# Local attention: normalising padded pixels in place, two pixel buffers, grouped softmax sums, and five value products moved to GpSimd

### What does this kernel compute?

```python
def _L1_conv_ref(x, w_out, b_out):              # 8 heads of 8 channels, 5 x 5 neighbours, zero padding
    patches = extract_patches(x)                # 25 shifted copies of the padded x
    p = patches.reshape(N, NHEADS, hdim, K2, H, W)
    q = x.reshape(N, NHEADS, hdim, 1, H, W)
    scores = (p * q).sum(axis=2, keepdims=True) # 25 score maps a head
    att = jax.nn.softmax(scores, axis=3)
    out = (p * att).sum(axis=3).reshape(N, D, H, W)
    return jnp.einsum('ndhw,od->nohw', out, w_out) + b_out[None, :, None, None]

x = x + _L0_conv_ref(_gn(x), ...)               # the result is called x1 in the kernel
x = x + _L1_conv_ref(_gn(x), w_out, b_out)
```

### What was edited?

- x1 is also stored with zero columns and rows (rows of 60 instead of 56), one store per unit of the window attention, into DRAM that was filled with zeros before. Loads bring padded strips straight into the working buffers, and ScalarE normalises them in place. The raw buffers are gone.
- The score pixels have four half buffers instead of two, so that those of one head ahead are in place. Half of the loads of heads 0 and 1 are issued once the first five image pairs of x1 are stored.
- Products of scores are 56 columns wide instead of up to 58, so each fits one PSUM bank; the borders of the mirrored maps are cleared by four small ScalarE operations a head. Their order starts with the largest shifts. Where dx is -1 the two operands are swapped.
- The 25 maps are no longer summed one by one for the softmax denominator: 5 groups of 16 small matmuls (four maps each), one eviction by ScalarE, four folding matmuls, and 5 full matmuls instead of 25.
- GpSimd takes 5 of the 50 value products of each head but the last (17 instead of 18 in the last). The reciprocal stands 9 products before the end of VectorE's list of a head, instead of 3 of 50.

```diff
-TILE = CH * (GR + R) * (W + R)
-HALF_PLANE = [(0, 0), (0, 1), (0, 2)] + [(dy, dx) for dy in (1, 2) for dx in range(-2, 3)]
+TILE = CH * (GR + R) * W
+HALF_PLANE = [(dy, dx) for dy in (2, 1) for dx in range(-2, 3)] + [(0, 2), (0, 1), (0, 0)]
...
-RECIPROCAL_AT = 47
+RECIPROCAL_AT = 9
 SCALE_AT = [1, 3]
-SHARE_AT = [9, 17]
-POOL_SHARE = [[range(0), range(0)]] * (LH - 1) + [[range(16, NK), range(16, NK)]]
+SHARE_AT = [[9, 13], [18, 21, 24]]
+POOL_SHARE = [[(16, 18), (17, 21, 22)]] * (LH - 1) + [[range(18, NK), range(15, NK)]]
...
-        raw = [room(CH * RAW) for _ in range(2)]
-        xs_halves = room(2 * GROUPS * HALO).rearrange("p (a g h w) -> p a g h w", a=2, g=GROUPS, h=HR)
+        xs_halves = [room(GROUPS * HALO).rearrange("p (g h w) -> p g h w", g=GROUPS, h=HR) for _ in range(4)]
...
+            def widen_x1(u):
+                sp.wait_ge(added, u + 1)
+                bp, row = u // NI, u % NI
+                src = xs[:, bp, :].rearrange("p (a i w) -> p a i w", i=NI, w=W)[:, :, row]
+                dst = x1_wide[:, bp].rearrange("p (a i) w -> p a i w", i=NI)[:, :, row, R:R + W]
+                sp.dma_start(dst, src).then_inc(x1_widened[bp > BP // 2], 16)
...
-            for bp in range(BP - 1):
+            for bp in range(BP // 2 + 1):
+                for u in range(bp * NI, (bp + 1) * NI):
+                    widen_x1(u)
                 store_x1(bp)
...
+            for j in range(2):
+                for a in range(2):
+                    for g in GROUP_ORDER[:EARLY]:
+                        load_for_scores(j, a, g, xs_early)
...
+            sp.wait_ge(x1_widened[1], 16 * NI * (BP // 2 - 1))
+            for j in range(2):
+                for a in range(2):
+                    for g in GROUP_ORDER[EARLY:]:
+                        load_for_scores(j, a, g, xs_loaded)
+                if j == 0:
+                    store_x1(BP - 1)
...
-                    i = nc.scalar.activation(dst[:, piece, :, R:R + W], buf[:, piece], ACT.Identity, bias=bias, scale=scale)
+                    pixels = X[:, n, :, R:R + W]
+                    i = nc.scalar.activation(pixels, pixels, ACT.Identity, bias=bias, scale=scale)
...
+            def place_parts(j):
+                act.wait_ge(parts_summed, j + 1)
+                if j:
+                    act.wait_ge(out_scaled, 2 * j)
+                nc.scalar.activation(lden_of_rows, PS[:, 4:8, 0:PIX], ACT.Copy).then_inc(parts_placed, 1)
...
+            def add_four_maps(j, q):
+
+                pe.wait_ge(lexp_done, SUB_PARTS * j + (4 * q + 3) // KS + 1)
+                if q == 0 and j:
+                    pe.wait_ge(evicted, 2 * j)
+                for i in range(GROUPS):
+                    for c in range(CH):
+                        src, dst = slice(i * GROUP, (i + 1) * GROUP), slice(c * GROUP, (c + 1) * GROUP)
+                        mm = nc.tensor.matmul(PS[dst, 4 + i, 0:PIX], ident[src, src], sc[j % 2][src, 4 * q + c, :],
+                                              start=q == 0, stop=q == QUADS - 1)
+                if q == QUADS - 1:
+                    mm.then_inc(parts_summed, 1)
+
+            def fold_parts(j):
+                pe.wait_ge(parts_placed, j + 1)
+                pe.wait_ge(lsub_done, SUB_PARTS * (j + 1))
+                for i in range(GROUPS):
+                    nc.tensor.matmul(PS[i * GROUP:(i + 1) * GROUP, 1, 0:PIX], fold, lden_of_rows[:, i],
+                                     start=True, stop=False)
...
-                if done == 0 and (j or half):
-                    pe.wait_ge(evicted, 2 * j + half)
+                if done == 0 and half:
+                    pe.wait_ge(evicted, 2 * j + 1)
+                elif done == 0:
+                    pe.wait_ge(parts_placed, j + 1)
```

More of the change, by code:

```diff
@@ L71, in slot_of, with mirrored_columns @@
     return (dy + R) * KS + dx + R
[L74 to L87, removed]
+def mirrored_columns(dx):
+    return max(0, dx), max(0, -dx), W - abs(dx)
 S_TILES = len(HALF_PLANE)
-UNITS_OF = [(t, s) for t, (dy, dx) in enumerate(HALF_PLANE) for s in range(len(segments(*region(dy, dx)[1::2])))]
-S_UNITS = len(UNITS_OF)
 GROUPS = 4
@@ L95, with t_dy @@
 STORES = 16 * GROUPS * CH
-ROOM = 50800
+CONSTS, ROOM = 2300, 50904
+ROW = W + 2 * R
+LINE = R * ROW + BP * H * ROW
+ZEROS = LINE // 12
+STRIP = GR * ROW
 SPREADS = 16 * GROUPS * GROUPS
 MAX_PARTS, SUB_PARTS = 4, KS
+QUADS = 5
 S_RING, V_RING = 3, 3
 W_BANKS = 2
-RECIPROCAL_AT = 47
+RECIPROCAL_AT = 9
 SCALE_AT = [1, 3]
-SHARE_AT = [9, 17]
-POOL_SHARE = [[range(0), range(0)]] * (LH - 1) + [[range(16, NK), range(16, NK)]]
+SHARE_AT = [[9, 13], [18, 21, 24]]
+POOL_SHARE = [[(16, 18), (17, 21, 22)]] * (LH - 1) + [[range(18, NK), range(15, NK)]]
 LATE = (LH - 1, 1)
 def shape_of(t):
-    _, rows, _, cols = region(*HALF_PLANE[t])
-    return rows, cols
+    return GR + HALF_PLANE[t][0], W
+def t_dy(t):
+    return HALF_PLANE[t][0]
 def vector_order():
@@ L130, in pool_order @@
         if j == LH:
-            order += own[0][:2] + [("scale", j - 2, 0), ("scale", j - 2, 1)] + own[0][2:] + own[1] + [("scale", LH - 1, 0)]
+            order += [("scale", j - 2, 0), ("scale", j - 2, 1)] + own[0] + own[1] + [("scale", LH - 1, 0)]
             break
@@ L137, in pool_order @@
             for half in range(2):
[L138 to L141, removed]
+                if n in SHARE_AT[half]:
+                    order.append(own[half][SHARE_AT[half].index(n)])
     return order
@@ L149, with s_buf @@
 V_AT = {step: n for n, step in enumerate(V_ORDER)}
[L150 to L168, removed]
+AT_FIRST = [("s", 0, 0), ("s", 0, 1), ("s", 1, 0), ("s", 1, 1), ("v", 0, 0), ("v", 0, 1)]
+LATER = [("s", j, a) for j in range(2, LH) for a in range(2)] + [("v", j, a) for j in range(1, LH) for a in range(2)]
+GROUP_ORDER = [0, 2, 1, 3]
+EARLY = len(GROUP_ORDER) // 2
+def s_buf(j, a):
+    return 2 * (j % 2) + a
 def merge_orders():
+    SUM_LAG = 1.5
+    TOTAL = 0.8
+    LOADING, FIRST_LOADS = 40.0, {("s", 0): 0.0, ("s", 1): 32.0, ("v", 0): 48.0}
     TIMES = {"max": 4.6, "sub": 2.25, "reciprocal": 2.65}
@@ L217, in merge_orders @@
             add("act", ("evict", j, half), 1.6, summed + [("scale", j - 1, half) if j else None], 0.1)
[L218 to L221, removed]
+            add("pool", ("scale", j, half), 3.0, [("evict", j, half), ("reciprocal", j)], 5.0)
@@ new lines, in merge_orders @@
+        for q in range(QUADS):
+            add("pe", ("quad", j, q), 1.0, [("exp", j, (4 * q + 3) // KS), ("quad", j, q - 1) if q else None,
+                                           ("evict", j - 1, 1) if j else None])
+        add("act", ("parts", j), 1.6, [("quad", j, QUADS - 1), ("scale", j - 1, 1) if j else None])
+        add("pe", ("fold", j), 1.0, [("parts", j), ("sub", j, SUB_PARTS - 1)])
+        for k in range(4 * QUADS, NK):
+            add("pe", ("total", j, k), TOTAL, [("exp", j, k // KS), ("total", j, k - 1) if k > 4 * QUADS else ("fold", j)])
@@ L222, in merge_orders @@
+        cleared = [("total", j - 2, NK - 1)] if j >= 2 else []
+        if j >= 2:
+            cleared += [("weight", n) for n, v in enumerate(V_ORDER) if v[1] == j - 2][-1:]
+            cleared += [s for s in RING_ORDER if s[:2] == ("value", j - 2)][-1:]
+        add("act", ("borders", j), 1.0, cleared)
+        for t in range(S_TILES):
             rows, cols = shape_of(t)
-            lo, hi = segments(rows, cols)[s]
-            last = s == len(segments(rows, cols)) - 1
-            before = ("copy", j, u - 1) if u else ("copy", j - 1, S_UNITS - 1) if j else None
+            before = ("copy", j, t - 1) if t else ("copy", j - 1, S_TILES - 1) if j else None
@@ L226, in merge_orders @@
             for a in range(2):
[L227 to L241, removed]
+                n = RING_AT[("score", j, t, a)]
@@ L242, in merge_orders @@
+                add("pe", ("sum", ("score", j, t, a)), 0.2 + 1.67e-3 * rows * cols,
+                    [("score", j, t, a), before, ("sum", RING_ORDER[n - 1]) if n else None], SUM_LAG if j else 0.1)
+            add("act", ("copy", j, t), (1 if HALF_PLANE[t] == (0, 0) else 2) * 0.5,
+                [("sum", ("score", j, t, 1)), ("borders", j)], 0.4 if j else 0.1)
     for j in range(LH):
         for half in range(2):
-            before = ("evict", j, 0) if half else ("evict", j - 1, 1) if j else None
+            before = ("evict", j, 0) if half else ("parts", j)
@@ L281, in merge_orders @@
         orders[eng].append(step)
-    sync = [(end[("pixels",) + LOADS[free_raw(n)] + (GROUPS - 1,)], ("load", n)) for n in range(SLOTS_AT_FIRST, len(LOADS))]
+    sync = []
+    for kind, j, a in LATER:
+        free = [("score", j - 2, S_TILES - 1, a)] if kind == "s" else [s for s in V_ORDER + RING_ORDER if s[:3] == ("value", j - 1, a)]
+        sync.append((max(end[s] for s in free), ("load", kind, j, a)))
     sync += [(end[("reciprocal", j)], ("spread", j)) for j in range(LH)]
@@ L286, in merge_orders @@
```

(106 more changed lines are left out.)

187 lines of the change are left out of this document (79 added, 108 removed).

### What does the profiler show before the change?

The page is one execution under the profiler, slowest core; times in us unless marked ns, Lnnn a source line. Parts: engine busy times, 40 slices in busy tenths (PEclk is TensorE's granted clock), DMA queues, the critical chain, the costliest instruction groups (busy, mean ns, idle before and its releaser), DMA issues.

```text
span 1960.4 us, 53519 instructions
## 1 busy us (share of the span) xinstructions
PE 1557.5 (79%) x21545; PEld 789.1 (40%) x21545; DVE 1627.2 (83%) x2105; ACT 1044.7 (53%) x1927; POOL 1162.3 (59%) x843
## 2 busy tenths in 40 slices
PE   5889999999999999244986949859598595994935
PEld 3667777777777777100221212212122121221413
DVE  5987777777777777479999999899999999999724
ACT  3566677766777666234455554554645545444200
POOL 4434544444545445004869969698796987964800
PEclk9999999999999999675997969969799697996968
DMA  6000000000000000422014140141401404005069
GB/s 266 1 1 33 4 29 33 0 33 0 33 0 33 0 41 14 115 52 52 2 45 112 29 114 16 43 113 28 111 20 43 113 25 113 21 14 223 23 231 401
DMA packets 46596, 126.42 MB, mean 64 GB/s; under 512 B 12644, under 2 KB 24932, under 8 KB 41316
## 3 DMA queue, kind: packets, MB, share of 16 engines
q1 hardware_dynamic: 46436, 124.04, 20.5%
HBM read 79.04 MB, written 38.54 MB: 60 GB/s over the span
## 4 chain that ended last, share of the span: by engine, by line
PE 51%; DVE 28%; issue 10%; ACT 5%; SPq 2%; DMA 1%; DVEq 1%; POOLq 0%; POOL 0%; ACTq 0%
PE PS L1380 11%; PE PS L1267 8%; DVE PS L1140 7%; PE PS L1357 7%; DVE arena L1159 6%; PE PS L1255 6%; PE PS L1343 5%; PE PS L1221 4%; PE PS L1246 3%; DVE consts L1101 3%; DVE arena L1148 2%; PE PS L1400 2%; DVE arena L1053 2%; DVE arena L1134 2%; PE PS L1225 2%
## 5 line engine op out<-in xcount | busy, mean ns | idle before, releaser
L777 POOL TENSOR_TENSOR arena<-arena 128x1856 f32<-128x1856 f32 (+8 forms) x182 | 670.8, 3726 | 237.5 <-ACT arena L911 188.5
L1159 DVE TENSOR_TENSOR arena<-arena,PS 128x1568 f32<-128x1568 f32 x382 | 658.9, 1781 | 26.8 <-PE PS L1380 25.2
L1343 PE MATMUL PS<-arena,consts 128*32 128x285 f32 (+10 forms) x2176 | 252.6, 540 | 197.8 <-POOL arena L777 128.0
L1380 PE MATMUL PS<-arena,consts 32*32 32x392 f32 x12800 | 385.3, 511 | 22.8 <-DVE arena L1159 22.3
L735 POOL TENSOR_TENSOR arena<-arena,consts 128x196 f32<-128x196 f32 x512 | 294.2, 609 | 161.5 <-ACT arena L825 157.0
L953 ACT ACTIVATE PS<-arena 128x392 f32<-128x392 f32 x382 | 190.9, 501 | 344.2 <-DVE arena L1159 342.3
L1267 PE MATMUL PS<-arena 128*128 128x96 f32 x2048 | 265.7, 273 | 3.1 <-ACT arena L838 1.6
L1267 PEld LDWEIGHTS PS<-arena 128*128 128x128 f32 x2048 | 249.9, 192 | 5.3 <-issue 3.5
L1357 PE MATMUL PS<-arena,consts 128*128 128x392 f32 x400 | 193.2, 578 | 52.2 <-DVE arena L1148 52.2
L742 POOL TENSOR_TENSOR arena<-arena 128x392 f32 (+1 forms) x64 | 78.6, 1228 | 255.2 <-DVE arena L1080 255.2
L1343 PEld LDWEIGHTS PS<-arena,consts 128*32 128x32 f32 x2176 | 50.3, 115 | 396.0 <-issue 182.2
(11 more groups left out here) (97 smaller groups left out, 1663.1 us busy)
## 6 DMA issues: line engine op xcount, KB each, us to landing
arena<-x_dram SPq DMA_DIRECT2D x32, 616.0 KB, 7.5
arena<-x_dram SPq DMA_DIRECT2D x240, 77.0 KB, 2.0
arena<-in_x_dram SPq DMA_DIRECT2D x8, 1568.0 KB, 14.7
x_dram<-arena SPq DMA_DIRECT2D x8, 1568.0 KB, 5.2
attn_dram<-arena SPq DMA_DIRECT2D x256, 49.0 KB, 1.9
arena<-x_dram SPq DMA_DIRECT2D x8, 1568.0 KB, 17.6
arena<-attn_dram SPq DMA_DIRECT2D x8, 1568.0 KB, 17.6
out_dram<-arena SPq DMA_DIRECT2D x8, 1568.0 KB, 24.7
```

Of the source, the lines that this page charges most:

```text
L777: nc.gpsimd.tensor_tensor(tile, x_part, by, ALU.mult).then_inc(pool_tile, 1)
L1159: nc.vector.tensor_tensor(by_channel(v_tiles[n % V_RING]), shifted_values(half, k), over_channels(PS[:, 2 + n % W_BANKS, 0:PIX]), ALU.mult ...
L1343: mm = nc.tensor.matmul(PS[g * GROUP:(g + 1) * GROUP, 0, 0:(hi - lo) * cols], fold, tile[:, (g * rows + lo) * cols:(g * rows + hi) * cols] ...
L1380: mm = nc.tensor.matmul(PS[dst, 4 + i, 0:PIX], ident[src, src], tile[src, c * PIX:(c + 1) * PIX], start=done == 0, stop=done == NK - 1)
```

### What were the times without the change?

| | before |
|---|---|
| median of 3 runs | 1964.77 us (1962.65 to 1965.63) |
| profiled execution, its own time | 1962.19 us |
| its span | 1960.4 us |
| busy VectorE / TensorE / GpSimd / ScalarE | 1627.2 / 1557.5 / 1162.3 / 1044.7 us |
| mean granted clock of TensorE | 0.897 |
| window attention, until about | 798 us |
| local attention, from its first product to its last normalisation | 844 to 1870 us |

### What did the forecast say?

The prediction took VectorE to set the pace before and GpSimd after, at 119 to 120 us a head. Savings of 28 us at the seam, 32 in the heads and 7 at the end make 67: 1898 us, range 1866 to 1930.

### Faster or slower?

The edit saved 5.9% of the run time.

| | before | after |
|---|---|---|
| median | 1963.72 us (4 runs, 1962.65 to 1965.63) | 1848.45 us (4 runs, 1845.85 to 1849.48) |
| ratio after / before | | 0.941 (95% interval 0.9394 to 0.9426) |
| profiled execution's span | 1960.4 us | 1847.3 us |
| busy VectorE / TensorE / GpSimd | 1627.2 / 1557.5 / 1162.3 us | 1566.1 / 1470.4 / 1230.4 us |

The change makes the kernel 115 us faster. The prediction of 1898 us, with a range of 1866 to 1930 us, asked for 67 us and was too cautious.

What follows compares the result with a forecast made beforehand.

Steps and rivals of the forecast that it cites:

- VectorE sets the pace before: Local attention before the change: seven heads take 123 us each, of which VectorE is busy for about 117.
- The seam: Window to local attention: pixels loaded early bring the first head's maximum from 901 to about 873 us, 28 us saved.
- Five products are 8.6 us of VectorE's work a head: Within a head: five value products fewer, at 1.72 us each, bring VectorE down to 109 us, plus some 5 of waits.
- GpSimd becomes the limit: Local attention after the change: with the pixel waits gone, GpSimd sets the head period, about 119 to 120 us.
- GpSimd at 119 to 120 us a head: Head period after the change: six at 119.5 us, one at some 112; 829 instead of 861 us, 32 us saved.
- 116 us of work and 3 us of waits: GpSimd per head: 95 us of scores, 7 of scaling, 16 of moved products, less one or two; some 3 of waits.
- give back one or two: GpSimd's score products: being narrower, they were to take one or two us a head off its work.
- Waits for ring tiles: GpSimd, each head: some 3 us standing still for buffers that hold products until TensorE has summed them.
- The first period, without scaling: First of the seven head periods, where GpSimd has no scaling to do: some 112 us.
- The end: Behind the last head: earlier reciprocal hides most of an 8.9 us spread wait, one more product costs 1.7; 7 us saved.
- The shorter denominator sums on TensorE are off the path: TensorE's softmax denominators: shortening them was to save nothing directly, apart from shorter waits for ring tiles.
- a fixed order on TensorE and ScalarE that no longer fits: Risk in the local attention: with GpSimd's new products, head period about 134 us, about 1984 us in all; slower: chance 0.04.

### Why was the prediction right in direction and too small?

The kernel went from 1963.7 to 1848.5 us, 115 us less; 1898 us, 67 us less, was forecast.

**Main cause.** The pipeline of one head of the local attention became shorter, 112.5 instead of 123.0 us, seven times: 73.5 of the 113 us between the spans. VectorE's work a head fell from 117.6 to 108.7 us, because five value products moved to GpSimd, and neither of the other engines held it at the old period. TensorE's busy time fell from 98 to 85 us, by the shorter denominator sums (24.65 us a head before, 11.6 after). GpSimd had 102.7 us of work and about 20 us of waits a head; with the moved products, and the swapped operands that made its products shorter, it works for 112 us with hardly a wait. Three parts were each taken back alone from the changed kernel (the order on the engines is then made anew):

- With the five value products back on VectorE, and the short DMAs of the reciprocal ahead of the pixel loads as in the changed kernel, it took 1905.6 us: the products are worth 57 us.
- With the denominators again by full matmuls it took 1933.2 us, and 1926.6 us with these placed earlier: without grouped sums 78 to 85 us are lost.
- With the operand swap for dx = -1 left out it took 1873.2 us: the swap is worth 25 us.

These numbers overlap and add up to more than the gain: what one part is worth depends on the others being there. The five products alone, added to the kernel before, made it 2062.2 us, 99 us slower; GpSimd then waited 8 us a head for pixels and 9 for ring tiles (the buffers that hold products until TensorE has summed them). The padded pixels in place and the two more score buffers were not taken back, so what they are worth by themselves is not shown.

**VectorE sets the pace before: right, but not the whole.** It was busy for about 117 of 123 us. TensorE, which the prediction passed over, was busy for 96 to 98 us of a head as well. In the chain of work that ended last, from 1023 to 1762 us, TensorE's sums hold 45.5% and VectorE's instructions 33%.

**The seam, 28 us forecast: right in size, in part by luck.** The first maximum starts 26.1 us earlier. But the first half of the pixels was forecast to be ready at about 815 us, and the first product starts at 822.4 us: the window attention ends 3 us later, and from its first normalisation to the first product it is 9.3 us instead of 5. From the first product to the first maximum it then takes 52.9 us instead of 57.7, which the forecast did not have. The two errors nearly cancel.

**Five products are 8.6 us of VectorE's work a head: right.** Its work in a head fell from 117.6 to 108.7 us, and with the products put back alone the period grew by 7.9 us (112.5 to 120.3).

**GpSimd becomes the limit: right in kind.** It is busy for 669.5 of the 675 us from 985 to 1660 us, its products and scalings hold 80% of the chain there, and making its work 3.9 us longer by undoing the swap made the period 3.3 us longer.

**GpSimd at 119 to 120 us a head: the step that failed.** The six periods with scaling took 113.1 us each, 112 of them work. The sum had 116 us of work and 3 us of waits.
- Narrower products were said to "give back one or two". The 26 score products came down by about 4.5 us (670.8 us busy for 182 before, 639.4 after: 26 of each are 95.8 and 91.3 us). The swap, which the sum left out, is most of it: undoing it lengthened them by 2.8 us a head. The 1.7 us that are left for the narrower products are as forecast. Before, products with dx = -1 took 4.16 us where dx = +1 took 3.46, at the same 1824 elements, so the term could have been read from that trace.
- The value products took 3.0 us instead of 3.3, 1.5 us a head. They were priced by the last head of before, where those with dx = -1 were not swapped; two of the five now moved are swapped, and undoing that made the five 1.1 us longer.
- Waits for ring tiles came to about 0.5 us a head, not 3.

Together (3 + 1.5 + 2.5 = 7) these cover the 6.4 us a head by which 119.5 was too long. The first period, without scaling, was 3 us shorter than forecast as well. The seven heads saved 73.5 instead of 32 us, which is 41 of the 48 us that the forecast fell short.

**The end, 7 us forecast: 8.6.** The wait of 8.9 us in front of the last normalisation was for the spread of the reciprocal; now it is 2.1 us, for a value sum. VectorE's waits from the last maximum on fell from 18.4 to 9.5 us in all. Another 4.9 us lie behind the last normalisation, where none were forecast. For 2.9 of them the reason is seen: GpSimd's last scaling is done by 1760.7 us, 0.6 us after VectorE has begun its normalisation, and the stores start; before, both waited for the same spread and the stores started 3.5 us behind it. The rest is not explained.

**"The shorter denominator sums on TensorE are off the path": wrong.** With the full sums TensorE again needs 24.5 us a head for them instead of 11.6, its busy time is 97.4 of 123 us, and VectorE stops for 0.9 us whenever a value sum, a full sum and a score sum meet. The prediction had no price for TensorE at all. Its mean busy share, some 79%, looks harmless; but while VectorE makes a product every 1.74 us, the value sum takes 0.87 us of that and a full sum 0.86, and nothing is left for a score sum of 1 us. The grouped form does 20 maps in 6.1 us, where 20 of the 25 full sums take about 20 us (an estimate from the 24.65 us of the 25), three times as long. This does not explain the miss in size, since the forecast assumed that TensorE would not limit, and with the grouped sums it does not; but without them the forecast time would not have been reached.

The Trainium skill's page "TensorE: Matmul & The Clock Gate", section "Measured speedup vs the span model", gives a measured speedup of 10.6 for packing 16 tiles of 32 x 32. The trace agrees that such small matmuls run beside one another: the 32 records of a value sum took 0.94 us together, where one record has 0.50 us. The ratio of three worked out above is another one, against full 128 x 128 matmuls.

The prediction named, as the way to a slower kernel, a fixed order on TensorE and ScalarE that no longer fits. That did not strike here. A relative of it was seen: with the products back on VectorE, the order of one spread and two loads in the DMA queue alone made 26 us (1931.7 or 1905.6 us).

### What carries over to other kernels?

When work is moved to an engine with slack, price it by the shapes, shifts and operand order of the very instructions that move, and count each engine's work per period: the new period is at least the largest of these sums. It can be longer where the fixed orders make engines wait for one another: with the full denominator sums placed early it was 122 us at 110, 97 and 113 us of work on VectorE, TensorE and GpSimd. The parts of such a change can't be judged one at a time. For TensorE compare what it must do between two products of its feeder with the time between these products, not its share of the whole. Where a kernel's engines run in fixed orders, the order of the DMA queue is one of them: put the short transfer that another engine waits for ahead of the long ones that are a head early.

### What did the runs show of the hardware that had not been expected?

GpSimd's time for a product of two SBUF operands depends on how they are shifted against each other, and on which operand is which. Before, at 1824 elements, one product took 4.16 us with dx = -1 and 3.46 us with dx = +1, and one of 1792 elements with dx = 0 and dy = 1 took 4.12 us:

```profile
1189.33 4.16 POOL L777 TENSOR_TENSOR arena<-arena 128x1824 f32<-128x1824 f32 x1
...
1193.44 4.12 POOL L777 TENSOR_TENSOR arena<-arena 128x1792 f32<-128x1792 f32 x1
...
1201.57 3.46 POOL L777 TENSOR_TENSOR arena<-arena 128x1824 f32<-128x1824 f32 x1
```

The order itself makes the difference. The same product with dx = -1 and dy = 1, in the changed kernel with only the swap undone, and then with the swap:

```profile
1272.35 4.10 POOL L774 TENSOR_TENSOR arena<-arena 128x1792 f32<-128x1792 f32 x1
```

```profile
1263.47 3.44 POOL L776 TENSOR_TENSOR arena<-arena 128x1792 f32<-128x1792 f32 x1
```

At 2016 elements (dy = 2) it is 4.5 us and 3.8 us. Over all shifts of the two shapes, undoing the swap raised the means from 3545 to 3672 ns and from 3949 to 4099 ns.

The Trainium skill's "GPSIMD Engine Reference", section "3.1 Elementwise — side-by-side cycle accounting", states 2.6 cycles an element and 4497 ns for a two-operand add of 2048 float32 elements. This case's 2016-element products average 3949 ns and lie between 3.8 and 4.6 us by shift, so one figure an element does not hold for them, and the measured numbers decide. The page's ratio to VectorE, 1.96, compares with 3.0 us against 1.78 us here for a value product, 1.7, where VectorE reads one operand from PSUM.

Why one order of operands is faster was not tried.
